# Causal q/k stacks: row-outermost loads, stores in five pieces, X first in both queues, all 128 rows in the score matmuls

### What does this kernel compute?

```python
x = x + _layernorm(_L0_attn_ref(_layernorm(x), L0_attn_filt))        # causal convolution, 256 taps
x = x + _layernorm(_L0_ffn_ref(_layernorm(x), ...))                  # 2 layers: windowed attention (8 heads of 64) + gated FFN
x = x + _layernorm(_L1_attn_ref(_layernorm(x), ...))                 # causal attention, 16 heads of 8
x = x + _layernorm(_L1_ffn_ref(_layernorm(x), ...))                  # routed experts, 2 of 16, and shared experts

def _L1_attn_ref(x, w_attn, b_attn, w_proj, b_proj):
    ...
    scale = 1.0 / np.sqrt(D).astype(np.float32)
    attn = jnp.einsum('bhqd,bhkd->bhqk', q, k) * scale
    mask = jnp.tril(jnp.ones((Tt, Tt), dtype=bool))
    attn = jnp.where(mask, attn, jnp.float32(-jnp.inf))
    probs = jax.nn.softmax(attn, axis=-1)
    out = jnp.einsum('bhqk,bhkd->bhqd', probs, v)
```

### What was edited?

The loads of a stack become one DMA each, with 24 rows outermost and the three copies inside (for q_stack a copy is one part further on; the DRAM buffer holds eight slots a batch, slots 0 to 4 with q's parts 0 1 2 0 1 and slots 5 to 7 with k's parts 0 1 2, so that q's first two parts are stored twice). The parts are stored in five DMAs as they become ready instead of one after the last. Rows 72 to 127 of all four stacks are zeroed by four DMAs from a zero tile, issued after the value copies of items 8 to 11 of the layers, and the rows of ones follow them. The score matmuls read all 128 rows instead of 72 or 75. At the start each sequence of X is loaded in two halves, one on the sync queue and one on the scalar queue, ahead of the Hankel tile.

```diff
--- before.py
+++ after.py
@@ -66,7 +66,7 @@
     NE = wrT.shape[1]
     assert x.shape[1:] == (SEQ, D) and TAPS == 2 * P and NB % 2 == 0 and NC_ == 3
 
-    split_dram = nc.dram_tensor("qk_split", [NB, 2, 3, D, SEQ], BF16, kind="Internal").ap()
+    split_dram = nc.dram_tensor("qk_split", [NB, 8, D, SEQ], BF16, kind="Internal").ap()
 
     with ExitStack() as whole:
         def sb(name, shape, dt=F32, ctx=whole):
@@ -181,6 +181,7 @@
         self.KS = [sb(f"k_stack{n}", [P, H2, SEQ], BF16) for n in range(NB)]
         self.PARTS = [sb(f"qk_parts{n}", [P, 2, 3, SEQ], BF16) for n in range(NB)]
         self.ONES = sb("stack_ones", [3, SEQ], BF16)
+        self.ZEROS = sb("stack_zeros", [P - 3 * 3 * D2, SEQ], BF16)
 
         self.MAXR = 3 * 3 * D2
         self.FULL = self.MAXR + 3
@@ -191,7 +192,7 @@
         self.st, self.mv = sb("cin_pieces", [P, 2 * NB, TB, 6]), sb("cin_mv", [P, 2 * NB, TB, 2])
         self.ve, self.neg, self.rs, self.sh = (
             sb("cin_" + k, [P, 2 * NB, TB]) for k in ("var", "neg_mean", "rstd", "shift"))
-        self.ones_ok, self.set_ok = steps("cat_ones"), steps("cat_stacks_set")
+        self.ones_ok, self.set_ok, self.cleared = steps("cat_ones"), steps("cat_stacks_set"), steps("cat_stacks_cleared")
         self.stats, self.rstd, self.shifted = steps("cin_stats", 3), steps("cin_rstd"), steps("cin_shifted")
         self.t_ok, self.x_ok, self.y_ok, self.tp, self.yt, self.vps, self.vst, self.w_ok = (
             steps("cin_" + k) for k in "t_ok x_ok y_ok tp yt vps vst weights_split".split())
@@ -211,30 +212,41 @@
         return a[:, n * TB:(n + 1) * TB, :]
 
 
+    def clear_rest(self, sp, k):
+
+        sp.wait_ge(self.ones_ok.sem, 2)
+        stack = (self.KS + self.QS)[k]
+        sp.dma_start(stack[self.MAXR:P, :, :], self.ZEROS[:, :].unsqueeze(1).to_broadcast([P - self.MAXR, self.H2, SEQ]))\
+          .then_inc(self.cleared.sem, 16)
+
     def set_ones(self, sp):
-        sp.wait_ge(self.ones_ok.sem, 1)
+        sp.wait_ge(self.cleared.sem, 16 * 2 * self.NB)
         for stack in self.KS:
             sp.dma_start(stack[self.MAXR:self.FULL, :, :], self.ONES[:, :].unsqueeze(1).to_broadcast([3, self.H2, SEQ]))\
               .then_inc(self.set_ok.sem, 16)
 
     def store(self, sp, n):
-        sp.wait_ge(self.p3.sem, self.p3.at(n))
-        sp.dma_start(self.split_dram[n].rearrange("k c d s -> d (k c) s"),
-                     self.PARTS[n][:, :, :, :].rearrange("p k c s -> p (k c) s")).then_inc(self.stored[n].sem, 16)
+
+        slots = self.split_dram[n].rearrange("k d s -> d k s")
+        parts = self.PARTS[n]
+        sp.wait_ge(self.p2.sem, self.p2.at(n, 1))
+        for first in (0, 3):
+            sp.dma_start(slots[:, first:first + 2, :], parts[:, 0, 0:2, :]).then_inc(self.stored[n].sem, 16)
+        sp.wait_ge(self.p2.sem, self.p2.at(n, 2))
+        sp.dma_start(slots[:, 5:7, :], parts[:, 1, 0:2, :]).then_inc(self.stored[n].sem, 16)
+        for k, slot in enumerate((2, 7)):
+            sp.wait_ge(self.p3.sem, self.p3.at(n, k + 1))
+            sp.dma_start(slots[:, slot, :], parts[:, k, 2, :]).then_inc(self.stored[n].sem, 16)
+        sp.wait_ge(self.stored[n].sem, 16 * 5)
 
     def load_stacks(self, sp, n, g):
 
-        GH, D2 = self.GH, self.D2
+        GH, D2, row = self.GH, self.D2, self.H2 * SEQ
         heads = slice(g * GH, (g + 1) * GH)
-        src = self.split_dram[n, 1, 0, g * GH, 0:1]
-        sp.dma_start(self.KS[n][0:self.MAXR, heads, :].rearrange("p h s -> p (h s)"),
-                     bass.AP(src.tensor, src.offset, [[0, 3], [self.H2 * SEQ, 3 * D2], [1, GH * SEQ]]))\
-          .then_inc(self.loaded[n][g].sem, 16)
-        for a in range(3):
-            rows = slice(3 * a * D2, 3 * (a + 1) * D2)
-            src = self.split_dram[n, 0, a, g * GH, 0:1]
-            sp.dma_start(self.QS[n][rows, heads, :].rearrange("p h s -> p (h s)"),
-                         bass.AP(src.tensor, src.offset, [[0, 3], [self.H2 * SEQ, D2], [1, GH * SEQ]]))\
+        for stack, slot, turn in ((self.KS[n], 5, 0), (self.QS[n], 0, D2 * row)):
+            src = self.split_dram[n, slot, g * GH, 0:1]
+            sp.dma_start(stack[0:self.MAXR, heads, :].rearrange("p h s -> p (h s)"),
+                         bass.AP(src.tensor, src.offset, [[row, 3 * D2], [turn, 3], [1, GH * SEQ]]))\
               .then_inc(self.loaded[n][g].sem, 16)
 
 
@@ -365,16 +377,18 @@
         tile = lambda a, n, t: a[:, n * TB + t, :]
         columns = lambda a, t: a[:, t * P:(t + 1) * P]
 
-        def load_x(eng, n):
-            eng.dma_start(X[:, n * TB:(n + 1) * TB, :], x[n].rearrange("(t p) d -> p t d", p=P)).then_inc(x_in[n].sem, 16)
+        def load_x(eng, n, k):
+            half = slice(k * TB // 2, (k + 1) * TB // 2)
+            eng.dma_start(X[:, n * TB:(n + 1) * TB, :][:, half, :], x[n].rearrange("(t p) d -> p t d", p=P)[:, half, :])\
+               .then_inc(x_in[n].sem, 16)
 
         with nc.Block() as block:
             @block.sync
             def _(sp):
                 rows = bass.AP(filt.tensor, 1, [[1, P], [1, 3 * P]])
+                for n in range(NB):
+                    load_x(sp, n, 1)
                 sp.dma_start(hank[:, :], rows).then_inc(hank_in.sem, 16)
-                for n in range(1, NB):
-                    load_x(sp, n)
                 sp.dma_start(mkf[:, :, :], masks[0]).then_inc(consts.sem, 16)
                 sp.dma_start(ident[:, :], masks[1]).then_inc(consts.sem, 16)
                 for k in range(2):
@@ -385,7 +399,8 @@
 
             @block.scalar
             def _(act):
-                load_x(act, 0)
+                for n in range(NB):
+                    load_x(act, n, 0)
                 act.wait_ge(zeroed.sem, 1)
                 act.activation(zero[:, :], zero[:, :], ACT.Identity).then_inc(zeroed.sem, 1)
 
@@ -434,7 +449,7 @@
                 for v in VN:
                     dve.memset(v[:, :, :], 1.0)
                 for n in range(NB):
-                    dve.wait_ge(x_in[n].sem, 16)
+                    dve.wait_ge(x_in[n].sem, 32)
                     norm_stats(IN, n, lambda t: tile(X, n, t))
                     if n == 0:
                         dve.wait_ge(hank_in.sem, 16)
@@ -761,9 +776,10 @@
                     after(sp, q["pv"], i - TB)
                     for lo, src in ((0, VN[t]), (WIN, VN[(t - 1) % TB])):
                         sp.dma_start(VX[t][lo:lo + WIN, :, :], src[lo:lo + WIN, :, :]).then_inc(q["vx"][t].sem, 16)
+                    if 8 <= i < 12:
+                        cin.clear_rest(sp, i - 8)
                 cin.set_ones(sp)
                 cin.store(sp, 0)
-                sp.wait_ge(cin.stored[0].sem, 16)
                 for g in range(2):
                     cin.load_stacks(sp, 0, g)
                 sp.wait_ge(cin.set_ok.sem, 32)
@@ -773,6 +789,7 @@
                 for n in SLOTS:
                     if n == 1:
                         pool.memset(cin.ONES[:, :].bitcast(F32), TWO_ONES).then_inc(cin.ones_ok.sem, 1)
+                        pool.memset(cin.ZEROS[:, :].bitcast(F32), 0.0).then_inc(cin.ones_ok.sem, 1)
                     if has(n, 2):
                         i = n - 2
                         after(pool, q["rot"], i, 2)
@@ -1253,7 +1270,6 @@
                 @block.sync
                 def _(sp):
                     cin.store(sp, 1)
-                    sp.wait_ge(cin.stored[1].sem, 16)
                     for g in range(2):
                         cin.load_stacks(sp, 1, g)
                     moe.load_biases(sp)
@@ -1337,12 +1353,12 @@
                         b, h = divmod(m, H2)
                         q, k = QS[b], KS[b]
                         if h % GH == 0 and s == 0:
-                            pe.wait_ge(loaded[b][h // GH].sem, 16 * 4)
+                            pe.wait_ge(loaded[b][h // GH].sem, 16 * 2)
                         if m >= 1:
                             pe.wait_ge(red.sem, red.at(m - 1, s + 1))
                         for i in A_BANKS[s]:
                             o = A[:, OFF[i]:OFF[i] + (i + 1) * P]
-                            pe.matmul(o, q[0:MAXR, h, i * P:(i + 1) * P], k[0:MAXR, h, 0:(i + 1) * P],
+                            pe.matmul(o, q[:, h, i * P:(i + 1) * P], k[:, h, 0:(i + 1) * P],
                                       start=True, stop=False, skip_group_check=True)
                             last = pe.matmul(o[:, i * P:], mk[:, 5, :], mk[:, 3, :], start=False, stop=True,
                                              skip_group_check=True)
@@ -1369,7 +1385,7 @@
                             pe.wait_ge(ex.sem, ex.at(m - 1, s + 1))
                         for j in B_BANKS[s]:
                             o = B[:, OFT[j]:OFT[j] + (TB - j) * P]
-                            last = pe.matmul(o, k[0:FULL, h, j * P:(j + 1) * P], q[0:FULL, h, j * P:],
+                            last = pe.matmul(o, k[:, h, j * P:(j + 1) * P], q[:, h, j * P:],
                                              start=True, stop=True)
```

### What did one profiled run look like?

One profiled execution on the slowest core, in us unless ns is written; L12 is line 12 of the kernel. 1 busy time (PEld: TensorE's weight loads), 2 busy tenths in 40 slices (PEclk: granted clock), 3 DMA queues, 4 the chain that ended last, 5 costly groups with the idle time before them and its releaser, 6 DMA issues.

```text
span 416.1 us, 8098 instructions; the slowest of 8 cores (413.0 to 416.1 us)
## 1 busy us (share of the span) xinstructions
PE 332.1 (80%) x2772; PEld 213.5 (51%) x2772; DVE 288.1 (69%) x781; ACT 240.4 (58%) x590; POOL 206.1 (50%) x292
## 2 busy tenths in 40 slices
PE   0516669998999899999984865879999999896990
PEld 0202347766777676767674554345455554554540
DVE  2555799987959687785836423977577776476977
ACT  1344378886768679676767611345466568442482
POOL 0353776873748466473704010325566658315375
PEclk9966899999999999999999868585599999995997
DMA  6502431620201111110110032122220000000001
GB/s 126 156 9 52 145 84 42 173 48 1 49 5 28 27 28 27 23 30 2 33 31 2 2 112 82 80 87 69 81 83 25 1 3 3 3 1 0 0 13 38
DMA packets 16622, 18.77 MB, mean 45 GB/s; under 512 B 6250, under 2 KB 13062, under 8 KB 15878
## 3 DMA queue, kind: packets, MB, share of 16 engines
q1 hardware_dynamic: 15286, 17.90, 15.3%
q10 hardware_dynamic: 528, 0.26, 0.3%
q0 software_dynamic: 768, 0.10, 0.1%
HBM read 11.70 MB, written 2.10 MB: 33 GB/s over the span
## 4 chain that ended last, share of the span: by engine, by line
PE 45%; DVE 21%; ACT 8%; DMA 7%; issue 5%; POOL 5%; SPq 1%; DVEq 0%; ACTq 0%; POOLq 0%
PE scores_a L1345 4%; PE o_t_quad L1384 4%; DMA q_stack<-qk_split 4%; PE scores_b L1372 3%; PE o_ps L825 3%; PE scores_b L1807 3%; DMA q_stack<-neg_max_parts 3%; PE qk_ps L913 2%; PE qk_ps L931 2%; POOL rnorm L801 2%; ACT L612 2%; PE ring L971 2%; DVE qk_normed L1113 2%; ACT ffn_gelu L612 2%; DVE qk_normed L1135 2%
## 5 line engine op out<-in xcount | busy, mean ns | idle before, releaser
L1555 DVE TENSOR_REDUCE maxima<-scores_a 128x1 f32<-128x512 f32 (+3 forms) x128 | 55.0, 486 | 15.9 <-PE scores_a L1347 15.3
L1499 ACT ACTIVATE probs_t<-scores_b 128x512 f32<-128x512 f32 (+1 forms) x96 | 45.1, 523 | 28.5 <-PE scores_b L1372 27.5
L1345 PE MATMUL scores_a<-k_stack,q_stack 72*128 72x512 bf16 (+3 forms) x128 | 42.6, 369 | 8.8 <-DVE maxima L1555 5.4
L801 POOL TENSOR_TENSOR rnorm<-sumsq,mhalf 128x16 f32<-128x16 f32 x16 | 46.6, 2911 | 2.8 <-DVE sumsq L1154 1.0
L1372 PE MATMUL scores_b<-q_stack,k_stack 75*128 75x512 bf16 (+3 forms) x128 | 35.0, 334 | 1.8 <-DMA q_stack<-neg_max_parts 1.3
L797 POOL TENSOR_TENSOR rot_a<-rot_a,rot_b 128x512 f32<-128x512 f32 x16 | 20.3, 1271 | 25.5 <-DVE rot_b L1144 25.5
L1347 PE MATMUL scores_a<-mk 128*128 128x128 bf16 x128 | 32.6, 257 | 0.0
L1015 ACT ACTIVATE o_t<-o_ps 128x512 f32<-128x512 f32 x16 | 9.6, 597 | 39.6 <-PE o_ps L834 39.6
L779 POOL TENSOR_TENSOR rot_a<-rot_a,rot_b 128x512 f32<-128x512 f32 x16 | 20.3, 1267 | 21.7 <-DVE rot_b L1095 21.7
L1309 POOL TENSOR_SCALAR_AFFINE_SELECT probs_t<-probs_t 128x384 f32<-128x384 f32 x64 | 24.3, 410 | 8.0 <-ACT probs_t L1499 7.8
L1345 PEld LDWEIGHTS scores_a<-k_stack,q_stack 72*128 72x128 bf16 x128 | 14.4, 114 | 26.1 <-DVE maxima L1555 18.0
(11 more groups left out here) (247 smaller groups left out, 964.7 us busy)
## 6 DMA issues: line engine op xcount, KB each, us to landing
vx<-v SPq DMA_DIRECT2D x32, 130.0 KB, 2.4
k_stack<-qk_split SPq DMA_DIRECT2D x4, 576.0 KB
q_stack<-qk_split SPq DMA_DIRECT2D x12, 192.0 KB
wq<-in_L_ffn_wqkv SPq DMA_DIRECT2D x2, 768.0 KB, 7.2
qk_split<-qk_parts SPq DMA_DIRECT2D x2, 768.0 KB, 3.9
w_routed<-in_L_ffn_Wr SPq DMA_DIRECT2D x1, 1024.0 KB, 5.4
w<-in_L_ffn_w SPq DMA_DIRECT2D x2, 341.0 KB
rot_const<-c_rot SPq DMA_DIRECT2D x1, 512.0 KB, 6.7
```

The costliest lines, as they stand in the source:

```text
L801: pool.tensor_tensor(rn[:, :], ss[:, :], mhalf[:, :], ALU.pow).then_inc(q["rn"].sem, 1)
L1345: pe.matmul(o, q[0:MAXR, h, i * P:(i + 1) * P], k[0:MAXR, h, 0:(i + 1) * P], start=True, stop=False, skip_group_check=True)
L1499: act.activation(PT[n % 3][c][:, lo:hi], B[:, lo:hi], ACT.Exp).then_inc(ex.sem, 1)
L1555: last = dve.tensor_reduce(MX[u % 2][:, m % MG, i:i + 1], A[:, OFF[i]:OFF[i] + (i + 1) * P], AX, ALU.max)
```

### How long did it take before?

| | us |
|---|---|
| median of 3 runs | 419.43 (418.55 to 420.07) |
| the profiled execution's own time | 417.86 |
| its span on the slowest core | 416.1 |
| PE busy | 332.1 (80%) |
| VectorE (DVE) busy | 288.1 (69%) |
| ScalarE (ACT) busy | 240.4 (58%) |
| GpSimd (POOL) busy | 206.1 (50%) |

### What was expected?

The prediction took TensorE's half clock in the causal block as the larger limit, beside stack loads on few DMA engines and the start's wait for X. 2 + 5 + 0.5 + 1.5 = 9 us gave 410.5 us, range 404 to 416.

### What happened to the run time?

Faster: a run takes 1.5% less time than it did.

The changed kernel takes 412.41 us (median of 4 runs, 411.95 to 412.88) against 418.99 us: ratio 0.9846, 95% interval 0.9811 to 0.9881; the medians differ by 6.6 us. In the profiled execution the cores span 403.9 to 411.2 us, mean 407.0, where they spanned 413.0 to 416.1, mean 414.6.

What follows compares the result with a forecast made beforehand.

Steps and rivals of the forecast that it cites:

- the main term: Causal block, 281 to 300 us and a little before: full rows bring TensorE 2.4 GHz instead of 1.2, counted 5 us.
- The clock (5 us forecast): Causal block, 281 to 300 us: at 2.4 GHz TensorE's 18.33 us fall to about 9.3; 5 us, discounted.
- VectorE would then set the pace: Causal block, 281 to 300 us: VectorE's 12.04 us become the limit, at best 7 us less there.
- Without the clock, near 415 us: Whole kernel: if full rows do not raise TensorE's clock, the sum ends near 415 us.
- The opening of the block (2 us forecast): Causal block start: faster stack loads of batch 0 remove waits of 3.44 us (TensorE) and 1.84 us (VectorE); 2 us counted.
- the earlier, split store adds nothing: Before the causal block: storing the parts earlier hides under the same FFN, so no gain.
- The maxima (0.5 us gained, by the forecast): Causal block: faster loads of batch 1 stop delaying the small loads of the maxima; 0.5 us gained.
- The load rate rose as forecast: Stack loads: 24 rows outermost give several times the 79 GB/s of three copies outermost.
- X first (1.5 us forecast): Kernel start: X ahead of the Hankel tile brings the first sequence some 2 us earlier; 1.5 us counted.
- the Hankel tile would then be the limit: Kernel start: with X first the Hankel tile comes later, so 1.5 us counted of some 2 us.
- Slower, near 423 us, by the clears: Layers: four clears of 11.6 us each delay value copies, clock does not rise; 8 us lost against 4; slower chance 0.07.

### Why was the prediction right on the time, and where its steps missed?

The prediction was 410.5 us in 404 to 416, from four terms: 2 us at the opening of the causal block, 5 us from the clock, 0.5 us from maxima no longer delayed, 1.5 us from X. Measured were 412.41 us, 6.6 us less than before where 9 were forecast. The direction and the main term hold, but two terms were too small and one had the wrong sign. That these nearly cancel is luck.

**Main cause.** The kernel is faster because TensorE gets its full clock in the part of the causal block before the first value products, once the score matmuls read 128 rows, and, second, because X comes first. Full rows alone, on the kernel before, gave a ratio of 0.9898 (0.9853 to 0.9943). X first alone gave 0.9964 (0.9914 to 1.0014), which by itself is no sure gain; but taken out of the changed kernel it raised the ratio from 0.9846 to 0.9958 (0.9925 to 0.9991). The two alone multiply to 0.9862, and the whole change measured 0.9846.

**The clock (5 us forecast).** Right in cause, and in size as far as the interval goes: alone, full rows gave 1.0% of 419 us, or 4.3 us (2.4 to 6.2). Before, TensorE was busy 18.33 of 19 us at a granted 0.50, on 72 and 75 rows. With 128 rows, and zeros in at least 53 of the 56 added, the clock was 1.00 from 280 to 288 us on the slowest core. With the rows put back and all else of the change kept it was 0.50 again from 280 to 290 us on the same core. At an equal clock the rows change nothing: 0.39 us for a score matmul of 512 columns at 1.00, with 72 rows or 128. The forecast that VectorE would then set the pace held for a few microseconds only (VectorE busy 4.00 of 4 us from 280 to 284, TensorE 3.89); after that both stood for the maxima. The Trainium skill, "TensorE: Matmul & The Clock Gate", section "Part 1: The HAM clock gate", says that the clock follows "how busy the PE has been recently". Taken as busy time, that differs from this trace, since TensorE was as good as fully busy at 0.50; the measurement decides, and here the rows made the difference.

**Without the clock, near 415 us.** This side sentence of the prediction failed: with 72 rows and the rest of the change the ratio was 0.9991 (0.9962 to 1.002), about 418.6 us. The terms do not add, as the time is that of the slowest core. With 72 rows the mean of the eight cores ended 2.8 us earlier than before (411.9 against 414.7 us, over the executions compared), but the slowest core ended 4.2 us after that mean, where it had been 2.2. In the profile that was a core which kept the half clock until 310 us, some 13 us longer than any other.

**The opening of the block (2 us forecast).** Mis-sized, and then given back. The first scores started 7.0 us earlier on the mean of the cores, 3.2 of them due to the start, so nearly 4 came from the loads. The forecast read the wait for the load, 3.44 us, on the core where it was shortest; the mean was 4.7. That the earlier, split store adds nothing was right within 0.5 us. But at the end the faster loads are worth nothing that can be measured: with the copies outermost again, as before, the ratio was 0.9868 (0.9844 to 0.9893).

**The maxima (0.5 us gained, by the forecast).** This step had the wrong sign. The forecast took faster bulk loads of batch 1 to be out of the way sooner. They are issued from 276.7 us on and keep some three quarters of the DMA engines busy from 279 to 290 us, just when the second group's maxima, 4 KB a load, have to reach q_stack. These landed after 8.5 us, against a median of 1.6, and TensorE stood for 6.9 to 7.5 us on every core, against 0.9 to 1.8 us before; after that its clock was down again (0.60 and 0.55 in the next eight microseconds). That took back the gain at the opening: with the copies outermost the first scores came 2.7 us later and the first value products 2.4 us earlier, at the same mean span within 0.5 us. With the bulk loads held back until those maxima had landed, the longest wait was 0.4 to 2.5 us and the mean span fell from 407.0 to 403.2 us; with one execution of that kernel to compare (410.41 us), this is shown in the trace and not with an interval. The order of the loads and the higher clock share the blame: with 72 rows and the new loads the maxima still landed after 8.3 us and more, but TensorE came later and stood for 3.2 to 4.0 us; full rows alone, with the old loads, already raised the wait to between 4.0 and 6.1 us, since TensorE comes to it earlier.

The load rate rose as forecast, from 79 GB/s to 193: the DMA share was 0.19 with three copies outermost and 0.76 with 24 rows outermost. The Trainium skill, "DMA: Bandwidth & Descriptors", section "Why a DMA increments its semaphore by 16 and not by 1", says that a DMA is spread over the largest number of engines, up to 16, that divides the slowest dimension of both its source and its destination. By that a source of 24 rows outermost, into 72 rows of a stack, uses 12 of 16 engines, and one of three copies uses 3; the shares 0.76 and 0.19 agree. The Trainium skill, "DMA: Bandwidth & Descriptors", section "Queues, rings and completion order", says that a DMA's completion signal lands only after every earlier write of that DMA engine, across its queues. That fits the maxima landing as the bulk ended; no run here separates it from plain sharing of the engines.

**X first (1.5 us forecast).** Too small. The first statistics start 4.3 us earlier on the mean of the cores, where 2 were forecast, and the layers 3.2 us earlier (27.2 against 30.5 us). The forecast was right that the Hankel tile would then be the limit (VectorE waits 0.5 to 4.7 us for it on the cores), but that cost less than thought. Taken out of the change, X first is worth 1.1%, or 4.7 us; no run shows why this is more than the lead. Alone on the old kernel it is worth about 1.5 us: there the mean of the cores ended 3.3 us earlier, but in the profile one core lost the lead again to a late clock.

**Slower, near 423 us, by the clears.** This did not come about. The clears run between the first layer copy and batch 0's causal statistics, and on the mean of the cores that stretch took 186.1 us before and 186.3 us after.

### What carries over to other kernels?

Where a stretch of short-contraction matmuls is fully busy and still shows half the clock, pad the contraction to 128 rows with zeros: it cost one zero tile and four DMAs off the path here, and alone gave two thirds of the gain. Before a bulk transfer is made faster, look at which small transfers of the critical path are due while it runs: a burst on most engines can hold back a 4 KB load longer than a slow trickle does (8.5 us against 5.8 here), so issue the bulk after it, and see which loads it meets then. A gain at one stage's entry counts only if no later wait and no slower core takes it back, so look for it again behind the next wait, on every core.

### What did the runs show of the hardware?

- Added rows raise the granted clock although at least 53 of the 56 hold only zeros: in the kernel before it was 0.50 from 281 to 300 us, and with 128 rows and nothing else changed 0.86 and 0.83 in the two tens of microseconds from 280 us.
- The same program can get its full clock at quite different moments on different cores. With X first alone and 72 rows, one core had 1.00 from 300 to 310 us, another 0.50 with TensorE busy all 10 us, and that one set the time. In the kernel before all eight cores rose between 297 and 301 us. What makes one core late was not found.
- A 4 KB load of 1.6 us (the median) took 8.5 us beside bulk loads of 2.3 MB at a DMA share of 0.73 to 0.84, some 12 of 16 engines. In the kernel before, where the same bulk went at a share of 0.20, some 3 engines, the longest took 5.8 us on the slowest core.
